# x loaded into the residual buffer, the bias added there in place by GpSimd, all weight remainders made by VectorE

## The edit

x is loaded in six groups straight into `res`, which has room for all of it, and both the statistics and the normalization read it there. The bias goes to the last tile of `nxt`. GpSimd no longer adds it during the support phase but in place in `res`, once all 16 tiles are normalized, between its other work in the first aggregation; VectorE waits for it before it takes up each finished tile. VectorE makes all four weight remainders; before, GpSimd made three of them. Two of the four loads of x tile 0 are issued by ScalarE. TensorE gets four more products of the identity behind the first transposition.

```diff
 
 
         nxt = sb("nxt", [P, NT, D])
-        XS = 3
-        x_in = nxt[:, 2:2 + 2 * XS, :]
+        bias_rows = nxt[:, NT - 1, :]
 
         res = sb("res", [P, NT, D])
+        X_GROUPS = ((0, 1), (1, 2), (2, 4), (4, 8), (8, 12), (12, 16))
 
         blk_hi = sb("blk_hi", [P, 2, N], fp32r)
         blk_lo = sb("blk_lo", [P, 2, N], fp32r)
...
             def group(q):
                 return slice(B * q, B * (q + 1))
 
-            def load_x(j, slot):
-                for q in range(G):
-                    sp.dma_start(x_in[group(q), 2 * slot:2 * slot + 2, :], x_rows[q, :, bass.ds(2 * j, 2), :])\
-                      .then_inc(s_x[slot], 16)
-
-            def reload_x(j, slot):
-                sp.wait_ge(s_h, 2 * (j - XS) + 2)
-                sp.wait_ge(s_xb, 2 * (j - XS) + 2)
-                load_x(j, slot)
+            def load_x(j, quarters=range(G)):
+                t0, t1 = X_GROUPS[j]
+                for q in quarters:
+                    sp.dma_start(res[group(q), t0:t1, :], x_rows[q, :, t0:t1, :]).then_inc(s_x[j], 16)
 
             def load_src(t, par):
                 for q in range(G):
                     sp.dma_start(nat[group(q), par, :].rearrange("b (c j) -> b c j", c=G), adj_src[q, t, :, :, :])\
                       .then_inc(s_nat[par], 16)
 
-            for t in range(2):
-                for q in range(G):
-                    sp.dma_start(x_in[group(q), t, :], x_rows[q, :, t, :]).then_inc(s_x_head[t], 16)
-                if t == 0:
-                    sp.dma_start(w_raw[:, 0:D], weight[0:P, :]).then_inc(s_w[0], 16)
+            load_x(0, (0, 1))
+            sp.dma_start(w_raw[:, 0:D], weight[0:P, :]).then_inc(s_w[0], 16)
+            load_x(1)
             sp.dma_start(w_raw[:, D:].rearrange("p (c n) -> p c n", n=D),
                          weight[P:, :].rearrange("(c p) n -> p c n", p=P)).then_inc(s_w[1], 16)
-            load_x(1, 1)
-            load_x(2, 2)
-            sp.dma_start(row_buf[:, :], bias.rearrange("(a n) -> a n", a=1).broadcast_to([P, D])).then_inc(s_bias, 16)
-            reload_x(3, 0)
-            reload_x(4, 1)
+            load_x(2)
+            load_x(3)
+            load_x(4)
+            load_x(5)
+            sp.dma_start(bias_rows, bias.rearrange("(a n) -> a n", a=1).broadcast_to([P, D])).then_inc(s_bias, 16)
             load_src(0, 0)
-            reload_x(5, 2)
-            reload_x(6, 0)
-            reload_x(7, 1)
-            sp.wait_ge(s_wlo, ND - 1)
-            sp.wait_ge(s_wlo2, 1)
+            sp.wait_ge(s_wlo, ND)
             load_src(1, 1)
 
             def keep(t, par):
...
                 nc.gpsimd.affine_select(out=m[:, :], in_=m[:, :], compare_op=ALU.not_equal, fill=v,
                                         base=0, pattern=[[-1, P]], channel_multiplier=1).then_inc(s_ident, 1)
 
-            for c in (0, 1, 3):
-                n = slice(c * D, (c + 1) * D)
-                pool.wait_ge(s_whi, c + 1)
-                nc.gpsimd.tensor_tensor(w_lo[:, n], w_raw[:, n], w_hi[:, n].bitcast(fp32), ALU.subtract)\
-                  .then_inc(s_wlo, 1)
-
-            def add_bias(t, place, loaded):
-                pool.wait_ge(*loaded)
-                nc.gpsimd.tensor_tensor(res[:, t, :], x_in[:, place, :], row_buf[:, :], ALU.add).then_inc(s_xb, 1)
-
-            pool.wait_ge(s_bias, 16)
-            for t in range(2):
-                add_bias(t, t, (s_x_head[t], 16 * G))
-            for t in range(2, 4):
-                add_bias(t, t, (s_x[1], 16 * G))
-            with pool.Fori(0, (NT - 4) // (2 * XS)) as i:
-                for e in range(2 * XS):
-                    slot = (2 + e // 2) % XS
-                    add_bias(2 * XS * i + 4 + e, 2 * slot + e % 2, (s_x[slot], 16 * G * (i + (2 if slot == 1 else 1))))
-
             nc.gpsimd.memset(col_sum[:, :], 0.0).then_inc(s_cinit, 1)
             nc.gpsimd.memset(same_row[:, :, :], 0.0).then_inc(s_same, 1)
             pool.wait_ge(s_same, 1)
@@ -320,18 +288,34 @@
                   .then_inc(s_csum, 1)
                 pool.wait_ge(s_csum, t + 1)
 
+            def add_bias(t):
+
+                nc.gpsimd.tensor_tensor(res[:, t, :], res[:, t, :], bias_rows, ALU.add).then_inc(s_xb, 1)
+
             def copy_x1(t):
                 pool.wait_ge(s_x1, t + 1)
                 nc.gpsimd.tensor_copy(res[:, t, :], row_buf[:, :]).then_inc(s_res, 1)
 
             pool.wait_ge(s_cinit, 1)
+            pool.wait_ge(s_bias, 16)
+            pool.wait_ge(s_h, NT)
+            add_bias(0)
+            add_bias(1)
             add_cols(0, 0)
+            add_bias(2)
             add_cols(1, 1)
-            with pool.Fori(0, NT // 2 - 1) as i:
+            add_bias(3)
+            with pool.Fori(0, NT // 2 - 2) as i:
                 copy_x1(2 * i)
                 add_cols(2 * i + 2, 0)
+                add_bias(2 * i + 4)
                 copy_x1(2 * i + 1)
                 add_cols(2 * i + 3, 1)
+                add_bias(2 * i + 5)
+            copy_x1(NT - 4)
+            add_cols(NT - 2, 0)
+            copy_x1(NT - 3)
+            add_cols(NT - 1, 1)
             copy_x1(NT - 2)
             copy_x1(NT - 1)
 
...
 
             pe.wait_ge(s_ident, 4)
 
-            for _ in range(WARM_UP):
-                nc.tensor.matmul(acc[:, SUM, 0:P], ident[:, :], ident[:, :], start=True, stop=True)
+            def idle_products(n):
+                for _ in range(n):
+                    nc.tensor.matmul(acc[:, SUM, 0:P], ident[:, :], ident[:, :], start=True, stop=True)
+
+            idle_products(WARM_UP)
             transpose_h(0, 0, False)
+            idle_products(FILL)
             support(0, 0, False, first=True, between=lambda: transpose_h(1, 1, False))
             support(1, 1, False)
             transpose_h(2, 0)
...
                 n = slice(c * D, (c + 1) * D)
                 nc.scalar.copy(w_hi[:, n], w_raw[:, n]).then_inc(s_whi, 1)
 
+            for q in (2, 3):
+                act.dma_start(res[B * q:B * (q + 1), 0, :], x_rows[q, :, 0, :]).then_inc(s_x[0], 16)
             root(0, 0, 1)
             split_weight(0)
             normalize(0, 0, 0, False)
...
                 if not isinstance(t, int) or t > 0:
                     dve.wait_ge(s_h1, t)
                     dve.wait_ge(s_res, t)
+                dve.wait_ge(s_xb, t + 1)
                 nc.vector.tensor_tensor(row_buf[:, :], acc[:, par, :], res[:, t, :], ALU.add).then_inc(s_x1, 1)
                 dve.wait_ge(s_x1, t + 1)
                 tile_stats(row_buf[:, :], 0, n)
@@ -784,39 +771,42 @@
                 norm(NT // 2 + 1 + t, 0, 1, n)
 
 
+            def split_weight(c):
+                dve.wait_ge(s_whi, c + 1)
+                n = slice(c * D, (c + 1) * D)
+                nc.vector.tensor_tensor(w_lo[:, n], w_raw[:, n], w_hi[:, n].bitcast(fp32), ALU.subtract)\
+                  .then_inc(s_wlo, 1)
+
             for t in range(2):
-                dve.wait_ge(s_x_head[t], 16 * G)
-                tile_stats(x_in[:, t, :], t, (STATS + NORM) * t)
+                dve.wait_ge(s_x[t], 16 * G)
+                tile_stats(res[:, t, :], t, (STATS + NORM) * t)
                 variance(t, t + 1)
                 norm(t, t, t + 1, (STATS + NORM) * t + STATS)
+                if t == 0:
+                    split_weight(0)
             split_hT(0, 0)
-            dve.wait_ge(s_whi, 3)
-            n = slice(2 * D, 3 * D)
-            nc.vector.tensor_tensor(w_lo[:, n], w_raw[:, n], w_hi[:, n].bitcast(fp32), ALU.subtract)\
-              .then_inc(s_wlo2, 1)
-            dve.wait_ge(s_x[1], 16 * G)
+            split_weight(1)
+            split_weight(2)
+            dve.wait_ge(s_x[2], 16 * G)
             dve.wait_ge(s_h, 2)
-            tile_stats(x_in[:, 2, :], 0, HEAD + PAIR)
+            tile_stats(res[:, 2, :], 0, HEAD + PAIR)
+            split_weight(3)
             split_hT(1, 1)
-            tile_stats(x_in[:, 3, :], 1, HEAD + PAIR + STATS)
+            tile_stats(res[:, 3, :], 1, HEAD + PAIR + STATS)
             variance(0, 2)
             norm(2, 0, 2, HEAD + PAIR + 2 * STATS)
-
-            with dve.Fori(0, (NT - 4) // (2 * XS)) as i:
-                for e in range(2 * XS):
-
-                    t, j = 2 * XS * i + e, XS * i + 2 + e // 2
-                    slot = (2 + e // 2) % XS
-                    n = HEAD + PAIR * j
-                    if e % 2 == 0:
-                        dve.wait_ge(s_x[slot], 16 * G * (i + (2 if slot == 1 else 1)))
-                    tile_stats(x_in[:, 2 * slot + e % 2, :], e % 2, n + STATS * (e % 2))
-                    if e % 2:
-                        variance(0, 2)
-                    if e % 2:
-                        norm(j + 1, 0, 2, n + 2 * STATS)
-                    split_support(t, e % 2)
-                    split_hT(t + 2, e % 2)
+            for j in range(3, len(X_GROUPS)):
+                dve.wait_ge(s_x[j], 16 * G)
+                with dve.Fori(X_GROUPS[j][0] // 2, X_GROUPS[j][1] // 2) as i:
+                    n = HEAD + PAIR * i
```

(28 more changed lines are left out.)

## The program it belongs to

```python
def layer0(h):   # gnn with weight and bias
    return adj @ (h @ weight) + bias

def adjacent_mat(a):
    a = a + eye
    deg = sum(a, axis=1)
    dinv = where(deg > 0, deg ** -0.5, 0)
    return dinv[:, None] * a * dinv[None, :]

def layer1(h):
    return (adj @ adjacent_mat((adj + adj.T) * 0.5)) @ h

h = maximum(layernorm(x), 0)
x = x + layer0(h)
h = maximum(layernorm(x), 0)
x = x + layer1(h)
```

## Where the time went without the edit

| | before |
|---|---|
| device time, median of 3 | 604.25 us |
| span of the profiled execution | 601.0 us |
| TensorE busy | 585.7 us, 97% |
| VectorE busy | 311.9 us, 52% |
| ScalarE busy | 257.6 us, 43% |
| GpSimd busy | 71.1 us, 12% |
| DMA, mean rate | 156 GB/s |

### One profiled run, no edit

The page is one execution under the profiler, slowest core; times in us unless marked ns, Lnnn a source line. Parts: engine busy times, 40 slices in busy tenths (PEclk is TensorE's granted clock), DMA queues, the critical chain, the costliest instruction groups (busy, mean ns, idle before and its releaser), DMA issues.

```text
span 601.0 us, 9068 instructions
## 1 busy us (share of the span) xinstructions
PE 585.7 (97%) x2602; PEld 483.9 (81%) x2602; DVE 311.9 (52%) x452; ACT 257.6 (43%) x831; POOL 71.1 (12%) x77
## 2 busy tenths in 40 slices
PE   7699999999999999999999999999999999999996
PEld 6588887888888888888888888888888888888885
DVE  5777757775665755985645435453531322313220
ACT  4365789886876864443331522143711212112110
POOL 3744012231232222000000000000000000000000
PEclk9799999999999999999999999999999999999999
DMA  7444189976667538799997676532143342343201
GB/s 192 110 101 105 70 202 268 280 221 184 174 214 195 175 133 215 168 236 219 221 219 196 194 201 186 165 99 110 40 148 146 105 145 99 109 153 97 95 17 35
DMA packets 71938, 93.82 MB, mean 156 GB/s; under 512 B 5744, under 2 KB 54896, under 8 KB 67824
## 3 DMA queue, kind: packets, MB, share of 16 engines
q1 hardware_dynamic: 71920, 93.61, 56.5%
HBM read 72.61 MB, written 20.97 MB: 156 GB/s over the span
## 4 chain that ended last, share of the span: by engine, by line
PE 90%; DMA 3%; DVE 3%; ACT 2%; SPq 1%; issue 1%; DVEq 0%; ACTq 0%
PE acc L343 29%; PE acc L345 29%; PE acc L344 29%; DMA nat<-in_adj_dram 2%; PE acc L352 1%; ACT blk_hi L530 1%; DMA nat<-in_L_gnn_weight_dram 1%; ACT acc L540 1%; SPq L187 1%; SPq L182 0%; DVE tr L749 0%; DVE blk_lo L757 0%; DVE hT_lo L734 0%; DVE stats L710 0%; DVE ln_t L715 0%
## 5 line engine op out<-in xcount | busy, mean ns | idle before, releaser
L343 PE MATMUL acc<-act_hi,blk_hi 128*128 128x512 f32 (+1 forms) x768 | 299.0, 389 | 1.6 <-DVE blk_lo L757 1.6
L345 PE MATMUL acc<-act_hi,blk_lo 128*128 128x512 f32 (+1 forms) x768 | 298.8, 389 | 0.0
L344 PE MATMUL acc<-act_lo,blk_hi 128*128 128x512 f32 (+1 forms) x768 | 298.8, 389 | 0.0
L343 PEld LDWEIGHTS acc<-act_hi,blk_hi 128*128 128x128 f32 x768 | 144.2, 188 | 32.2 <-issue 2.4
L345 PEld LDWEIGHTS acc<-act_hi,blk_lo 128*128 128x128 f32 x768 | 144.2, 188 | 30.0
L344 PEld LDWEIGHTS acc<-act_lo,blk_hi 128*128 128x128 f32 x768 | 144.2, 188 | 29.8
L757 DVE TENSOR_TENSOR blk_lo<-tr,blk_hi 128x1024 fp32r<-128x1024 f32 (+2 forms) x64 | 109.8, 1716 | 84.8 <-ACT blk_hi L621 51.3
L530 ACT ACTIVATE blk_hi<-tr 128x128 fp32r<-128x128 f32 x256 | 75.3, 296 | 23.0 <-PE acc L345 20.3
L675 ACT CAST blk_hi<-tr 128x2048 fp32r<-128x2048 f32 x16 | 30.6, 1914 | 125.4 <-PE acc L345 125.4
L621 ACT CAST blk_hi<-tr 128x1024 fp32r<-128x1024 f32 x32 | 33.6, 1051 | 104.7 <-PE acc L345 100.6
L951 DVE TENSOR_TENSOR res<-acc,res 128x512 f32 (+1 forms) x16 | 11.1, 692 | 105.6 <-PE acc L345 105.6
(11 more groups left out here) (58 smaller groups left out, 286.2 us busy)
## 6 DMA issues: line engine op xcount, KB each, us to landing
nat<-in_adj_dram SPq DMA_DIRECT2D x64, 256.0 KB, 5.4
adj_t_blocks<-tr SPq DMA_DIRECT2D x16, 1024.0 KB, 3.9
nat<-in_adj_dram SPq DMA_DIRECT2D x128, 128.0 KB, 3.3
tr<-adj_t_blocks SPq DMA_DIRECT2D x32, 512.0 KB, 5.1
tr<-adj_t_blocks SPq DMA_DIRECT2D x16, 1024.0 KB, 4.8
out_dram<-res SPq DMA_DIRECT2D x64, 64.0 KB, 1.6
nxt<-in_x_dram SPq DMA_DIRECT2D x28, 128.0 KB, 2.6
nat<-in_L_gnn_weight_dram SPq DMA_DIRECT2D x1, 768.0 KB, 4.9
```

Source lines behind the costliest of these rows:

```text
L343: nc.tensor.matmul(dst, w[0], a[0], start=first, stop=False)
L344: nc.tensor.matmul(dst, w[0], a[1], start=False, stop=False)
L345: return nc.tensor.matmul(dst, w[1], a[0], start=False, stop=last)
```

## A guess before measuring

TensorE was taken to bound nearly everything except the first 25 us, where VectorE's normalization of tiles 2 and 3 did. About 6 us gained, 0.5 to 1 given back, net about 5.5: 598.7 us, range 596.5 to 601.8.

## Timing with the edit

About level: a run takes 0.41% less time than it did.

| | before | after |
|---|---|---|
| device time, median of 20 runs each | 604.13 us | 601.00 us (599.82 to 604.73) |
| ratio of after to before | | 0.9959 (95% interval 0.9948 to 0.9969) |
| span of the profiled execution | 601.0 us | 599.2 us |

A forecast was written before the change was run, and what follows sets the result against it.

The forecast's parts named there:

- The stalls at the head: Normalization of tiles 2 and 3: four small VectorE operations lose about 4.2 us beside GpSimd's bias additions; removing these wins it.
- Three more weight subtractions on VectorE: First 25 us: about 0.7 us each, 2.1 us added, taken as cancelling against stalls from GpSimd's subtractions that go away.
- the two engines hold each other up: First 25 us: GpSimd's bias additions and VectorE's small operations delay each other; 1.18 to 1.22 us each instead of 0.16.
- The weight: Head: two of tile 0's four x loads issued from ScalarE, so the rest of the weight starts about 0.9 us earlier.
- The clock: After the head's gap: with a shorter gap TensorE's clock dips less, perhaps 1 to 2 us.
- The support phase thus ends about 6 us earlier, and what follows moves with it: End of the support phase: about 6 us earlier; everything after it, bound by TensorE, shifts by the same amount.
- The additions beside the first aggregation: First aggregation: sixteen moved bias additions mostly fall into VectorE's idle time; one may reach TensorE, 0.5 to 1 us lost.
- The way to slower: First adjacency tiles: half of sixteen additions reach TensorE at 1.2 us each, 9.6 against 6 gained, about 608 us; slower 0.04.
- The sum: Whole kernel: net gain about 5.5 us, giving 598.7 us.

## Afterwards

### Why the prediction was right at the head and wrong behind it

**The stalls at the head: the cause right, the size a little too large.** The prediction said that four small VectorE operations in the normalization of tiles 2 and 3 lose 4.2 us because GpSimd adds the bias meanwhile, and counted all of it as won. They did go from 4.80 us together to 0.65, but the transposition of tile 3 moved up by only 3.69 us: TensorE had been idle for 3.26 us ahead of tile 2 and could not win more than about that. Three more weight subtractions on VectorE were taken to cancel against stalls that went away; the first of the four operations began 0.43 us later (15.38 instead of 14.95). With eight additions of GpSimd put back at that place, without any other change, three of the operations took 1.18 to 1.20 us again, the first 0.58, and the kernel 606.45 us instead of 601.0. The prediction's reading that the two engines hold each other up is shown for one side only: the eight additions took 9.90 us, 1.24 us each, no more than a later pair (2.54 us) beside a VectorE that was mostly idle. In the run with the additions put back the reciprocal among the small operations, which has one input, stayed at 0.17 us, while the two-input operations after it were held. The Trainium skill, "SBUF — State Buffer", section "Who interferes with whom", says that a VectorE operation with two SBUF inputs contends with a GpSimd operation that reads SBUF, and that one with a single input, outside certain modes, does not; the trace of that run agrees with it for these operations. The operation with one tensor input that was held (`TENSOR_SCALAR`, 1.22 us before and 0.58 in that run) would by this rule have been in such a mode; no run here shows its mode.

**The weight: the start right, and nothing won by it.** With two of tile 0's loads issued from ScalarE, the load of the rest of the weight was to start 0.9 us earlier. It was issued at 4.09 instead of 4.92 us, but took 5.67 instead of 4.94 from there and landed at 9.76 instead of 9.86: 0.1 us was left. The Trainium skill, "DMA: Bandwidth & Descriptors", section "Issuing engines are not separate DMA queues", says that issuing from several engines saves only issue time, as the transfers share the same 16 DMA engines; the trace agrees.

**The clock: right.** 1 to 2 us were to come from a smaller dip of TensorE's clock. Between 15 and 30 us it was granted 0.75 before and 1.00 after; the 12 products of tile 2's support, up to the transposition of tile 4, shrank from 4.84 to about 3.0 us, the new wait of 1.07 us taken off. With the eight additions put back, and the gap of TensorE with them, the clock behind the gap was 0.50 to 0.52 for 10 us. Without the new wait tile 4 would have been transposed 5.9 us earlier than in the kernel before. So the head gave the 6 us that were forecast: the stalls 3.7, less than their term, and the clock 2.2 (the products, and the transposition of tile 3 ahead of them), a little more than its own.

**"The support phase thus ends about 6 us earlier, and what follows moves with it": wrong, and this is the step that failed.** It took the loop over the pairs of tiles to be bound by TensorE after the change because it was so before. The change also rewrote that loop on VectorE and put the five small operations of the next pair's normalization behind the split of a support tile. That split waits for TensorE's last product of that tile, so the next transposition waited for product, ScalarE's copy, split, small operations and normalization one after the other. The pairs, from one even tile's transposition to the next, grew from 6.41 to 6.9 us, and the first waited 1.07 us more. This late place is the main cause why the change gained 2.5 to 3.1 us and not 5.5, while the gain itself comes from GpSimd's additions being gone from the head: with those operations put back ahead of the split, and nothing else altered, the pairs take 6.40 us and the kernel takes 597.56 us instead of 601.0, 6.1 us below the 603.66 us of the kernel before in the same runs (0.9893 of its time, where the change alone has 0.9959). With the late order put alone into the kernel before, its pairs grew to 6.77 us and it took 605.42 us instead of 603.66. VectorE's busy share said nothing of it: its busy time in the stretch from 30 to 45 us even fell, from 11.47 to 11.22 us, while TensorE lost 0.58 us.

**The additions beside the first aggregation: right.** 0.5 to 1 us was to be given back. One VectorE subtraction that TensorE waits for took 2.73 us instead of 2.26, the lead over the kernel before shrank from 2.49 to 1.92 us there, and with the additions left out the kernel took 600.77 us, not told apart from 601.0. The way to slower, half of the sixteen additions reaching TensorE, did not happen.

**The sum.** 598.7 us was forecast and 601.0 measured; the forecast gain of 5.5 us lacks the loss in the pairs, 2.3 us over five of them and about 1 us in the first. In the profiled executions the head gave 5.9 us, the pairs took 3.4 of it and the additions 0.6, which leaves the lead of 1.9 us. That 601.0 us still lies in the forecast range is luck: no term of the sum, and no way to slower, was of this kind.

### What to carry to other kernels

When a diff rewrites a loop, follow each engine's order of instructions in it and ask for every wait which engine's latest result it now needs, even where the reason for the change lies elsewhere: five operations of 0.16 us, moved behind a wait, made the loop 0.5 us a round longer. An engine that is full before a change is bound by its own work only as long as its inputs keep arriving early; look how long before use they are ready (here 0.9 us). Work moved away from an engine that it holds up pays where that engine is on the path, and costs little where it has slack: here 3.7 us at the head against 0.6 us in the aggregation.

### What the runs showed of the hardware that was not expected

- Not every GpSimd operation holds VectorE up. In the kernel after, sixteen small selects on GpSimd (128x32 each) run from 2.52 to 8.44 us, and two-input VectorE operations between 5.22 and 5.99 us still take 0.16 to 0.18 us. The selects read their tile in place, so the rule cited above, taken for every GpSimd operation that reads SBUF, would have them held; the measurement goes against it here.
- Executions of one kernel differ by whether TensorE's clock dips. Of the 20 runs of the kernel after, the four longest (602.8 to 604.73 us) have a mean granted clock of 0.993, the others 0.996 to 0.999. A stall of 1.85 us was followed by a clock of 0.69 for 5 us in the kernel with the order mended, and one of 1.87 us at the same place by none in the profiled execution of the kernel after; what decides it stays open.
